# A selective-scan block between two gated feed-forward blocks: plain float32 value projection, one Softplus, deeper h and dbx, later sums, no hardware loop

## The chip, the cores and the metric

One NeuronCore of one Trainium2 chip runs the whole kernel. The metric is the device time of one execution in microseconds (us), the median over runs. TensorE, VectorE, ScalarE, GpSimd and SyncE each work through their own list of instructions in order and wait for each other on semaphores. In the profile they are PE (PEld is its weight load), DVE, ACT, POOL and SP.

## The reference, cut to what matters

`x` has shape (8, 2048, 512), all in float32. Three residual blocks follow each other: feed-forward, selective scan, the same feed-forward again.

```
def ffn(x):                       # W_r, W_k, W_v are 512 x 512
    x_prev = x shifted by one position, zeros first
    xr = mu_r * x + (1 - mu_r) * x_prev
    xk = mu_k * x + (1 - mu_k) * x_prev
    return sigmoid(xr @ W_r.T) * (square(relu(xk @ W_k.T)) @ W_v.T)

def attn(x):                      # N = 16 states, rank 64
    dt_r, Bm, C = split(x @ x_proj_w.T + x_proj_b)
    dt = softplus(dt_r @ dt_proj_w.T + dt_proj_b)
    h[l] = exp(dt[l] * A) * h[l-1] + dt[l] * x[l] * Bm[l]     # A = -exp(A_log)
    return sum over n of h[l, :, n] * C[l, n]

x = x + 0.5 * ffn(layernorm(x))
x = x + attn(layernorm(x))
x = x + 0.5 * ffn(layernorm(x))
```

## The kernel before

The 16384 positions are 32 chunks of T = 512, four to a batch. A chunk of x lies as four tiles of 128 positions x 512 channels; inside the blocks channels stand on the partitions, in DG = 4 groups of 128. Iteration i of the program works on several chunks at once, at different stages ("lags"): chunk i-1 is scanned, chunk i-2 (written as lag 2) is in its second feed-forward, chunk i in its first and in the projections, chunk i+1 (lag -1) begins.

An iteration is cut into PHASES = 64 phases, one for each pair of state n and channel group g. In phase p of the scanned chunk

- ScalarE first computes the decay `dec` = Exp(dt * A) of phase p+1 (AHEAD = 1) into one of two PSUM buffers,
- VectorE runs the scan of phase p (`tensor_tensor_scan`, L636) from `dec` and `dbx` into `h`, and then `sum_column` (L652), which adds h times C into x, for the unit SUM_LATER = 4 phases back,
- TensorE first turns h back into positions x channels (`turn_h`, L737: four 128 x 128 transposes into one of the two buffers of `h_tok`), in phase p for the unit of phase p-4. Unit v waits until unit v-2 has been summed, since it takes that unit's buffer,
- GpSimd computes `dbx` = u * B for all four groups of a state in one operation (`drive`, L468), one per four phases (a slot), and keeps the last column of h as `state`.

All other work is spread over the phases by `timetable`. ORDER lists the pieces that pass through a ring of four PSUM banks: T1, T2, Z (transposes of normalized x), K and R (key and gate projections of a feed-forward), V (value projection), P, C, D (projections of the scan block), each for four groups or tiles k. PE_COST gives each step of a piece its share of the 64 phases. A piece is read by ScalarE or VectorE from the phase in which TensorE fills its bank, plus LATER. For V that is 0: `gate_value` (L700) stands in VectorE's list in the phase in which TensorE's list fills the bank, if that phase has room. A T piece is read by two scaled copies of ScalarE (L551) and then mixed by VectorE (L686). `normalize` (L588) makes xn, in three places per chunk, from statistics of VectorE (L670, L679).

K and R are float32 matmuls, four steps per piece. V is split: ScalarE squares relu(k) and rounds it to fp32r (`key_high`, L559), GpSimd computes the rest `key_low` (L439), and TensorE adds up three products of high and low parts in fp32r, 12 steps per piece. Softplus is written as relu(d) + ln(1 + exp(-|d|)): Abs (L577), Relu (L579), Exp (L594), and for all four groups together Ln (L600), with the last addition on GpSimd (L433).

h and dbx hold two states each. The middle 28 iterations are a hardware loop of seven turns with four iterations each; there the waits compare with a value computed from the turn (`count`). The four iterations ahead of the loop and the four behind it are written out.

Of the kernel before, what the change touches and what calls it, by code (L numbers as in the profile page):

```python
# [6 lines left out]
F32R = mybir.dt.float32r  # L23
ALU = mybir.AluOpType
ACT = mybir.ActivationFunctionType

P = 128
T = 512
# [8 lines left out]
BG = 2  # L37

# [3 lines left out]
SUM_LATER = 4  # L42
# [3 lines left out]
def some(piece, lag, *ks):  # L46
# [7 lines left out]
ORDER = (some("K1", 0, 3) + some("R1", 0, 0, 1, 2, 3)  # L54
# [21 lines left out]
def timetable():  # L76
# [8 lines left out]
    begun_at, filled_at, read_at, split_at, normed_at = {}, {}, {}, {}, {}  # L85
# [20 lines left out]
    for p, k in in_turn:  # L106
        at = filled_at[p, k] + LATER[p[0]]
        for s in range(ACT_STEPS[p[0]]):
            at = place(act, at + (p[0] == "K" and s >= 1), p, k, s)
        read_at[p, k] = at  # L110
        if p == "D":
            at = place(act, at + 1, "E", k, 0)
        if (p, k) == ("D", DG - 1):
            at += LOGARITHMS
            act[at % PHASES].insert(0, (at // PHASES, "L", 0, 0))
            give_pool(at, "dt", 0)
        if p[0] == "K":
            split_at[p, k] = give_pool(at, "K" + p[1], k)
# [16 lines left out]
    check_order(begun_at, filled_at, read_at, split_at, normed_at)  # L135
# [3 lines left out]
def check_order(begun_at, filled_at, read_at, split_at, normed_at):  # L139
# [7 lines left out]
    for which in "12":  # L147
        assert begun_at["K" + which, 0] > max(read_at["T" + which, g] for g in range(DG)), ("K", which)
        assert begun_at["V" + which, 0] > max(split_at["K" + which, g] for g in range(DG)), ("V", which)
# [10 lines left out]
class Step:  # L160


    def __init__(self, i, turn, chunks):
        self.i, self.turn, self.chunks = i, turn, chunks
# [19 lines left out]
def macaron_kernel(nc, x, ident, wr_t, wk_t, wv_t, mu_r, mu_k, xp_t, xp_b, dt_t, dt_b, a_log, scratch, out):  # L184
# [3 lines left out]
    fills_per_chunk = len(ORDER)  # L188
    assert chunks % PER_BATCH == 0 and chunks >= 8 and (PER_BATCH * fills_per_chunk) % RING == 0

    with ExitStack() as ctx:  # L191
# [6 lines left out]
        rates = {}  # L198

        def sem(name, per_chunk=0):  # L200
            semaphore = ctx.enter_context(nc.semaphore(name))
            rates[semaphore.name] = per_chunk
            return semaphore

# [4 lines left out]

        w_v_high = sb("w_v_high", [P, DG, D])  # L210
        w_v_low = sb("w_v_low", [P, DG, D])
# [17 lines left out]
        relu = sb("relu", [P, DG, T])  # L229
        key_high = sb("key_high", [P, DG, T])  # L230
        key_low = sb("key_low", [P, DG, T])
# [9 lines left out]
        dbx = sb("dbx", [P, 2, DG, T])  # L241
        h = sb("h", [P, 2, DG, T])
        w_v_raw = h[:, 0]
# [13 lines left out]
        v_scaled = sem("v_scaled")  # L257
        v_high = sem("v_high")
        a_exp = sem("a_exp")
        x_in = [sem(f"x_in{b}", 4) for b in range(RING)]  # L260
        stored = sem("stored", 16)
        scratch_in = sem("scratch_in", 32)
        b_in = [sem(f"b_in{b}", 16 * N // BG // 2) for b in range(2)]
        filled = sem("filled", fills_per_chunk)
        done = [sem(f"done{b}", fills_per_chunk / RING) for b in range(RING)]
        bn_done = [sem(f"bn_done{k}", TT) for k in range(3)]
        stats_ready = [sem(f"stats_ready{k}", TT) for k in range(3)]
        small = [sem(f"small{k}", 4) for k in range(3)]
        normed = [sem(f"normed{k}", TT) for k in range(3)]
        turned = sem("turned", 2 * DG)  # L270
        carried = sem("carried", 4)
        squared = sem("squared", 2 * DG)
        rounded = sem("rounded", 2 * DG)
        key_split = sem("key_split", 2 * DG)
        x_added = sem("x_added", 2 * TT)
        exp_done = sem("exp_done", DG)
        log_done = sem("log_done", DG)
        dt_ready = sem("dt_ready", DG)
        u_ready = sem("u_ready", DG)
        dbx_ready = sem("dbx_ready", N)  # L280
        saved = sem("saved", N)
        dec_ready = sem("dec_ready", N * DG)
        scanned = sem("scanned", N * DG)
        h_turned = sem("h_turned", N * TT)
        summed = sem("summed", N * TT)

        def count(it, semaphore, value):

            if it.turn is None:
                return value if value > 0 else None
            assert value > 0 and rates[semaphore.name] > 0
            return it.turn * int(PER_BATCH * rates[semaphore.name]) + value
# [10 lines left out]
        def bank_filled(it, j, piece, k):  # L306

            return filled, count(it, filled, fills[j, piece, k] + 1)

        def read_through(it, j, piece, k):  # L310

            b = bank(j, piece, k)
            return done[b], count(it, done[b], fills[j, piece, k] // RING + 1)
# [25 lines left out]
        def _(sp):  # L339
            for dst, src in ((eye[:], ident), (mu[:, 0], mu_r), (mu[:, 1], mu_k), (b_x[:], xp_b),  # L340
                             (neg_a[:], a_log), (w_k[:], wk_t), (w_r[:], wr_t), (w_v_raw, wv_t), (w_x[:], xp_t),
                             (w_dt[0:RANK, :], dt_t), (w_dt[RANK:RANK + 1, :], dt_b)):
                sp.dma_start(dst, src).then_inc(weights_in, 16)
# [7 lines left out]
            def dram_chunk(tensor, it, j):  # L351
                chunk = tensor[j] if it.turn is None else tensor[it.turn * PER_BATCH + j]
                return chunk.rearrange("(t p) d -> p t d", p=P)

            def body(it):
                if it.has(3):
                    j = it.i - 3

                    sp.wait_ge(x_added, count(it, x_added, TT * (ffn_number(1, j) + 1)))
                    sp.dma_start(dram_chunk(out, it, j), xs[:, j % RING]).then_inc(stored, 16)  # L360
                    sp.wait_ge(stored, count(it, stored, 16 * (j + 1)))
                if it.has(-1):
                    j = it.i + 1
                    sp.dma_start(xs[:, j % RING], dram_chunk(x, it, j)).then_inc(x_in[j % RING], 16)
                if it.has(1):
                    for group in range(2, N // BG):

                        sp.wait_ge(dbx_ready, count(it, dbx_ready, N * (it.i - 1) + BG * (group - 1)))
                        load_b(it.i - 1, group)
                if it.has(0):  # L370
# [5 lines left out]
                    if (at := count(it, dbx_ready, N * j - BG)) is not None:  # L376
# [3 lines left out]
                    sp.wait_ge(scratch_in, count(it, scratch_in, 32 * (j + 1)))  # L380
                    load_b(j, 0)
                    if (at := count(it, dbx_ready, N * j)) is not None:
# [8 lines left out]
        def _(pool):  # L391
# [8 lines left out]
            pool.tensor_scalar(w_v_raw, w_v_raw, 0.25, None, ALU.mult).then_inc(v_scaled, 1)  # L400
            pool.wait_ge(v_high, 1)
            pool.tensor_tensor(w_v_low[:].bitcast(F32R), w_v_raw, w_v_high[:], ALU.subtract)
# [3 lines left out]
            def scale_and_shift(it, j, kind):  # L406

                pool.wait_ge(stats_ready[kind], count(it, stats_ready[kind], TT * (j + 1)))

                if (at := count(it, normed[kind], TT * j)) is not None:  # L410
# [5 lines left out]
                pool.wait_ge(small[kind], count(it, small[kind], 4 * j + 2))  # L416
                pool.tensor_tensor(rstd[:, kind], rstd[:, kind], minus_half[:], ALU.pow).then_inc(small[kind], 1)
                pool.wait_ge(small[kind], count(it, small[kind], 4 * j + 3))
# [10 lines left out]
            def step_sizes(it, j):  # L429

                for g in range(DG):
                    pool.wait_ge(log_done, count(it, log_done, DG * j + g + 1))
                    pool.tensor_tensor(dt[:, j % 2, g], dt[:, j % 2, g], relu[:, g], ALU.add).then_inc(  # L433
                        dt_ready, 1)

            def split_key(it, j, which, k):

                pool.wait_ge(rounded, count(it, rounded, DG * ffn_number(KIND[which], j) + k + 1))
                pool.tensor_tensor(key_low[:, k].bitcast(F32R), relu[:, k], key_high[:, k], ALU.subtract).then_inc(  # L439
                    key_split, 1)  # L440

            def driving_terms(it, j):


                if (at := count(it, dbx_ready, N * j)) is not None:
                    pool.wait_ge(dbx_ready, at)
                for g in range(DG):
                    pool.wait_ge(dt_ready, count(it, dt_ready, DG * j + g + 1))
# [393 lines left out]
```

## Time and profile before

| | |
|---|---|
| device time, median of 3 runs | 4710.54 us (4709.92 to 4711.08) |
| span of the profiled execution | 4708.3 us |
| its instructions | 62495 |
| busy: TensorE, VectorE, ScalarE, GpSimd | 86%, 95%, 63%, 75% |
| mean granted TensorE clock | 0.964 |
| HBM | 44 GB/s over the span |

The profile is of one execution; its span is from the first to the last instruction, 2.2 us below the median of the runs, so times from it are used as they are. Busy is the union of an engine's records. Neighbouring instructions of an engine overlap by 0.05 to 0.1 us, so the distance from start to start is shorter than the duration shown. A float32 matmul of 128 x 512 appears as two records, an fp32r one as one. TensorE's ends are modelled; its starts are better to go by.

### The profile page before, as it was taken

To read this page: it belongs to the slowest core of one execution; us is meant where nothing else is said; L and a number is where in the kernel's file an instruction comes from. 1 tells how busy PE (TensorE), PEld (TensorE's weight loads), DVE (VectorE), ACT (ScalarE), POOL (GpSimd) and SP (SyncE) were. 2 spreads that over 40 slices of the span, in tenths; PEclk is the share of its full clock that TensorE was granted. 3 is DMA by queue.
4 is the path that set the end of the run, shared out by engine and by line. 5 is a ranking of instruction groups with operands and counts; after the bars stand their busy time and mean duration, and the time that the engine had idled before them with its cause. 6 is when DMAs were issued, how large, how long until landed. Compare 5 with 4: busy or idle time off the path is not lost. (4 is left out here: it accounts for less than half of the span.)

```text
span 4708.3 us, 62495 instructions
## 1 busy us (share of the span) xinstructions
PE 4042.5 (86%) x17664; PEld 2490.8 (53%) x17664; DVE 4483.4 (95%) x5729; ACT 2977.6 (63%) x4899; POOL 3513.1 (75%) x2188
## 2 busy tenths in 40 slices
PE   5788988988988888988888888988988888988966
PEld 3455555555555555555555555555555555555544
DVE  1899999999999999999999999999999999999995
ACT  3566766656766666766666666666766666766653
POOL 2777787777887787777777777777877777877773
PEclk8799999999999999999999999999999999999978
DMA  1011111111110111110111110111110111110110
GB/s 67 27 41 46 50 50 37 41 50 46 50 50 28 51 50 46 50 51 28 50 46 49 51 46 32 50 46 51 50 46 32 50 46 50 50 46 32 41 41 23
DMA packets 73416, 210.50 MB, mean 45 GB/s; under 512 B 6273, under 2 KB 6529, under 8 KB 72642
## 3 DMA queue, kind: packets, MB, share of 16 engines
q1 hardware_dynamic: 73026, 205.98, 12.5%
q8 instruction: 162, 2.65, 0.2%
q14 instruction: 228, 1.87, 0.1%
HBM read 171.35 MB, written 34.60 MB: 44 GB/s over the span
## 5 line engine op out<-in xcount | busy, mean ns | idle before, releaser
L468 POOL TENSOR_TENSOR dbx<-u,b_all 128x2048 f32<-128x2048 f32 x512 | 2333.4, 4557 | 1.4 <-issue 1.2
L505 ACT ACTIVATE dec<-dt,neg_a 128x512 f32<-128x512 f32 x2048 | 1417.0, 692 | 1407.8 <-DVE h L636 1362.7
L636 DVE TENSOR_TENSOR_SCAN h<-dec,state,dbx 128x512 f32<-128x512 f32 x1536 | 1951.2, 1270 | 25.3 <-POOL state L452 11.1
L737 PEld LDWEIGHTS h_tok<-eye,h 128*128 128x128 f32 x8192 | 1011.6, 144 | 1452.5 <-issue 1147.4
L737 PE MATMUL h_tok<-eye,h 128*128 128x128 f32 x8192 | 1292.9, 282 | 504.3 <-DVE h L636 416.2
L652 DVE SCALAR_TENSOR_TENSOR xs<-h_tok,bc_tok,xs 128x512 f32<-128x512 f32 x2048 | 1484.1, 725 | 27.1 <-PE h_tok L737 24.1
L787 PE MATMUL ring<-mixed,w_k 128*128 128x512 f32 x2048 | 1016.2, 611 | 41.3 <-DVE mixed L686 41.3
L787 PE MATMUL ring<-w_r,mixed 128*128 128x512 f32 x2048 | 996.3, 595 | 0.0
L636 DVE TENSOR_TENSOR_SCAN h<-dec,dbx 128x512 f32<-128x512 f32 x512 | 618.4, 1208 | 14.4 <-ACT dec L505 12.7
L426 POOL TENSOR_TENSOR xs<-xs,gated 128x512 f32<-128x512 f32 x256 | 327.3, 1284 | 331.6 <-DVE gated L700 328.4
L787 PEld LDWEIGHTS ring<-mixed,w_k 128*128 128x128 f32 x2048 | 354.0, 197 | 268.3 <-issue 251.5
L439 POOL TENSOR_TENSOR key_low<-relu,key_high 128x512 fp32r<-128x512 f32 x256 | 325.7, 1278 | 169.3 <-ACT key_high L559 169.3
L787 PEld LDWEIGHTS ring<-w_r,mixed 128*128 128x128 f32 x2048 | 341.4, 191 | 196.0 <-issue 194.7
L551 ACT ACTIVATE mixed<-ring,one_mu 128x512 f32<-128x512 f32 x512 | 328.3, 683 | 143.5 <-PE ring L778 141.4
L686 DVE SCALAR_TENSOR_TENSOR mixed<-ring,mu,mixed 128x512 f32<-128x512 f32 x512 | 362.3, 740 | 42.4 <-ACT mixed L551 42.4
L452 POOL TENSOR_TENSOR state<-h,ones 128x4 f32<-128x4 f32 x510 | 102.9, 202 | 393.6 <-DVE h L636 393.2
L787 PE MATMUL ring<-w_v_high,key_high 128*128 128x512 f32 x1024 | 335.0, 429 | 22.8 <-DVE gated L700 22.8
L787 PE MATMUL ring<-w_v_low,key_high 128*128 128x512 f32 x1024 | 335.9, 432 | 0.0
L787 PE MATMUL ring<-w_v_high,key_low 128*128 128x512 f32 x1024 | 316.4, 417 | 0.0
L588 ACT ACTIVATE xn<-xs,shift,rstd 128x512 f32<-128x512 f32 x384 | 289.9, 803 | 38.0 <-POOL shift L419 38.0
L778 PE MATMUL ring<-eye,xn 128*128 128x128 f32 x1536 | 232.0, 284 | 88.1 <-ACT xn L588 52.3
L670 DVE BATCH_NORM_STATS2 stats<-xs 128x6 f32<-128x512 f32 x384 | 249.9, 679 | 26.4 <-POOL neg_a L404 26.1
(54 smaller groups left out, 3010.8 us busy)
## 6 DMA issues: line engine op xcount, KB each, us to landing
b_all<-scratch_b SPq DMA_DIRECT2D x256, 512.0 KB, 3.6
xs<-in_x SPq DMA_DIRECT2D x32, 1024.0 KB, 5.5
out_y<-xs SPq DMA_DIRECT2D x32, 1024.0 KB, 5.2
w_k<-in_wk_t SPq DMA_DIRECT2D x1, 1024.0 KB
w_r<-in_wr_t SPq DMA_DIRECT2D x1, 1024.0 KB
h<-in_wv_t SPq DMA_DIRECT2D x1, 1024.0 KB
scratch_b<-bc_t SPq DMA_DIRECT2D x64, 16.0 KB
w_x<-in_xp_t SPq DMA_DIRECT2D x1, 192.0 KB
```

Of the source, the lines that this page charges most:

```text
L426: pool.tensor_tensor(xs[:, j % RING, t], xs[:, j % RING, t], gated[:, t % 2], ALU.add).then_inc(x_added, 1)
L439: pool.tensor_tensor(key_low[:, k].bitcast(F32R), relu[:, k], key_high[:, k], ALU.subtract).then_inc(key_split, 1)
L468: pool.tensor_tensor(dbx[:, n % 2], u[:], b_n, ALU.mult).then_inc(dbx_ready, 1)
L505: act.activation(dec[:, unit % 2], dt[:, j % 2, g], ACT.Exp, scale=neg_a[:, g, n:n + 1]).then_inc(dec_ready, 1)
L551: ins = act.activation(mixed[:, step, k, 1:T + 1], src, ACT.Copy, scale=one_mu[:, step, k:k + 1])
L588: act.activation(xn[:, t], xs[:, j % RING, t], ACT.Identity, scale=rstd[:, kind, t:t + 1], bias=shift[:, kind, t:t + 1]).then_inc(normed[k ...
L636: dve.tensor_tensor_scan(h[:, n % 2, g], dec[:, unit % 2], dbx[:, n % 2, g], 0.0 if j % PER_BATCH == 0 else state[:, n, g:g + 1], ALU.mult ...
L652: dve.scalar_tensor_tensor(out=xs[:, j % RING, t], in0=h_tok[:, unit % 2], scalar=bc_tok[:, j % 2, t, N + m:N + m + 1], in1=xs[:, j % RING ...
L670: dve.bn_stats(stats[:, kind, step], xs[:, j % RING, step]).then_inc(bn_done[kind], 1)
L686: ins = dve.scalar_tensor_tensor(out=dst, in0=ring[:, b], scalar=mu[:, step, k:k + 1], in1=dst, op0=ALU.mult, op1=ALU.add)
L737: ins = pe.transpose(h_tok[:, unit % 2, g * P:(g + 1) * P], h[:, m % 2, g, t * P:(t + 1) * P], eye[:])
L787: ins = pe.matmul(dst[0:PROJ] if what == "P" else dst, stationary, moving, start=(step == 0), stop=(step == PE_STEPS[what] - 1))
```

## The change

The value projection becomes four steps of plain float32 per piece: `key_high`, `key_low` and the two halves of W_v go. Softplus becomes one activation of ScalarE, from the bank into dt. In the freed room h holds four states and dbx three, and the waits that free a place of them look back as far. SUM_LATER becomes 6. ORDER has all of K1 at the start of the iteration instead of one piece there and three at the end of the one before; PE_COST, ACT_STEPS, LATER and STATS_SLOT change with it. The order of the lists inside a phase (TensorE: turn_h, then the pieces) stays. All 36 iterations are written out, and every wait is for a constant (`after` in place of `count`).

```
-ORDER = (some("K1", 0, 3) + some("R1", 0, 0, 1, 2, 3)
+ORDER = (some("K1", 0, 0, 1, 2, 3) + some("R1", 0, 0, 1, 2, 3)
...
-         + some("T1", -1, 2) + some("V2", 2, 2) + some("T1", -1, 3) + some("V2", 2, 3)
-         + some("K1", -1, 0, 1, 2))
-PE_COST = {"T": 0.8, "Z": 0.5, "C": 0.3, "V": 0.25}
-PE_STEPS = {"T": 1, "Z": 1, "K": DG, "R": DG, "V": 3 * DG, "P": DG, "C": 1, "D": 1}
-ACT_STEPS = {"T": 2, "Z": 1, "K": 3, "R": 1, "V": 0, "P": 2, "C": 1, "D": 2}
-LATER = dict(T=0, Z=1, K=1, R=1, V=0, P=1, C=0, D=0, mix=1)
-LOGARITHMS = 4
-STATS_SLOT = 9
+         + some("T1", -1, 2) + some("V2", 2, 2) + some("T1", -1, 3) + some("V2", 2, 3))
+PE_COST = {"T": 0.8, "Z": 0.5, "C": 0.3}
+PE_STEPS = {"T": 1, "Z": 1, "K": DG, "R": DG, "V": DG, "P": DG, "C": 1, "D": 1}
+ACT_STEPS = {"T": 2, "Z": 1, "K": 2, "R": 1, "V": 0, "P": 2, "C": 1, "D": 1}
+LATER = dict(T=0, Z=1, K=1, R=1, V=0, P=1, C=0, D=1, mix=1)
+STATS_SLOT = 10
-SUM_LATER = 4
+SUM_LATER = 6
+H_DEEP = 4
+DBX_DEEP = 3
...
-            for i in range(-1, 3):
-                body(Step(i, None, chunks))
-            with eng.Fori(0, (chunks - PER_BATCH) // PER_BATCH) as turn:
-                for i in range(3, 3 + PER_BATCH):
-                    body(Step(i, turn, chunks))
-            for i in range(chunks - 1, chunks + 3):
-                body(Step(i, None, chunks))
+            for i in range(-1, chunks + 3):
+                body(Step(i, chunks))
...
-                if (at := count(it, scanned, DG * (N * j + n - 1))) is not None:
-                    pool.wait_ge(scanned, at)
-                if n >= 2:
-                    save_state(j, n - 2)
-                elif j > 0:
-                    save_state(j - 1, n - 2 + N)
+                if (at := after(DG * (N * j + n - DBX_DEEP + 1))) is not None:
+                    pool.wait_ge(scanned, at)
+                    save_state(*divmod(N * j + n - DBX_DEEP, N))
...
-                elif what == "D" and step == 0:
-                    act.activation(dt[:, j % 2, k], src, ACT.Abs)
                 elif what == "D":
-                    act.activation(relu[:, k], src, ACT.Relu).then_inc(free, 1)
+                    act.activation(dt[:, j % 2, k], src, ACT.Softplus).then_inc(free, 1)
...
-                    if (at := count(it, h_turned, TT * (N * j + n - 1))) is not None:
+                    if (at := after(TT * (N * j + n - H_DEEP + 1))) is not None:
                         dve.wait_ge(h_turned, at)
...
-                if (at := count(it, summed, N * TT * j + unit - 1)) is not None:
+                if (at := after(N * TT * j + unit - 1)) is not None:
                     pe.wait_ge(summed, at)
                 for g in range(DG):
                     ins = pe.transpose(h_tok[:, unit % 2, g * P:(g + 1) * P],
-                                       h[:, m % 2, g, t * P:(t + 1) * P], eye[:])
+                                       h[:, (N * j + m) % H_DEEP, g, t * P:(t + 1) * P], eye[:])
...
                 if piece[0] == "V":
-
-                    return ((key_low if part == 1 else key_high)[:, c, cols].bitcast(F32R),
-                            (w_v_low if part == 2 else w_v_high)[:, c].bitcast(F32R))
+                    return key[:, c, cols], w_v[:, c]
```

The timetable that follows from these constants has, in phases of an iteration: T2 filled in 18, 20, 23 and 26; V1 filled in 20, 23, 25 and 28 and gated in 21, 23, 25 and 28; P read in 46; D read in 49, 50, 50 and 51; T1 filled in 53, 55, 58 and 61; V2 filled in 55, 57, 60 and 63 and gated in 56, 57, 60 and 63. The additions A2.2 and A2.3 of GpSimd move to the first slot of the next iteration.

## Rows read from the trace of the kernel before

**Rows 1.** The page, busy time (share of the span) and instructions of each engine:

```profile
PE 4042.5 (86%) x17664; PEld 2490.8 (53%) x17664; DVE 4483.4 (95%) x5729; ACT 2977.6 (63%) x4899; POOL 3513.1 (75%) x2188
```

**Rows 2.** Stretches: length, busy time (instructions) by engine, granted clock, DMA, GB/s:

```profile
300.00:4500.00 4200.00, 3691.47 (x16375) 2273.57 (x16374) 4155.31 (x5305) 2747.49 (x4531) 3246.00 (x2014) 0.98 0.13 45
...
593.40:597.10 3.70, 1.28 (x5) 1.25 (x6) 3.70 (x6) 2.46 (x4) 0.09 (x1) 0.82 0.08 30
1100.00:1103.40 3.40, 0.96 (x7) 0.75 (x7) 3.40 (x6) 2.53 (x5) 3.40 (x4) 1.00 0.01 2
```

**Rows 3.** VectorE in order of time: start, us, what [idle before <- releaser]:

```profile
136.59 4.57 DVE L636 TENSOR_TENSOR_SCAN h<-dec,dbx 128x512 f32<-128x512 f32 x4 [12.69 <-ACT dec L505]
...
593.83 0.68 DVE L670 BATCH_NORM_STATS2 stats<-xs 128x6 f32<-128x512 f32 x1
594.43 1.26 DVE L636 TENSOR_TENSOR_SCAN h<-dec,state,dbx 128x512 f32<-128x512 f32 x1
595.61 0.72 DVE L652 SCALAR_TENSOR_TENSOR xs<-h_tok,bc_tok,xs 128x512 f32<-128x512 f32 x1
596.25 0.67 DVE L700 SCALAR_TENSOR_TENSOR gated<-gate,ring 128x512 f32<-128x512 f32 x1
596.85 1.27 DVE L636 TENSOR_TENSOR_SCAN h<-dec,state,dbx 128x512 f32<-128x512 f32 x1
598.04 0.72 DVE L652 SCALAR_TENSOR_TENSOR xs<-h_tok,bc_tok,xs 128x512 f32<-128x512 f32 x1
598.69 1.39 DVE L686 SCALAR_TENSOR_TENSOR mixed<-ring,mu,mixed 128x512 f32<-128x512 f32 x2
...
975.42 1.28 DVE L636 TENSOR_TENSOR_SCAN h<-dec,state,dbx 128x512 f32<-128x512 f32 x1 [3.02 <-POOL state L452]
```

**Rows 4.** VectorE's waits between 300 and 4500 us: total, times, longest:

```profile
DVE xs L652 <- PE h_tok L737: 15.7, 22, 2.3
```

**Rows 5.** Groups of instructions: busy us, mean ns of one | idle before:

```profile
L556 ACT ACTIVATE relu<-ring 128x512 f32<-128x512 f32 x256 | 149.7, 585 | 58.9 <-PE ring L787 58.7
L600 ACT ACT_TABLE_LOAD x32 | 41.1, 1283 | 0.6
L439 POOL TENSOR_TENSOR key_low<-relu,key_high 128x512 fp32r<-128x512 f32 x256 | 325.7, 1278 | 169.3 <-ACT key_high L559 169.3
L468 POOL TENSOR_TENSOR dbx<-u,b_all 128x2048 f32<-128x2048 f32 x512 | 2333.4, 4557 | 1.4 <-issue 1.2
```

**Rows 6.** TensorE in order of time:

```profile
595.82 1.11 PE L737 MATMUL h_tok<-eye,h 128*128 128x128 f32 x4 [2.98 <-DVE h L636]
...
606.85 0.65 PE L737 MATMUL h_tok<-eye,h 128*128 128x128 f32 x4 [1.12 <-DVE h L636]
607.34 1.02 PE L787 MATMUL ring<-mixed,w_k 128*128 128x512 f32 x2
608.20 0.60 PE L737 MATMUL h_tok<-eye,h 128*128 128x128 f32 x4
...
610.36 0.60 PE L737 MATMUL h_tok<-eye,h 128*128 128x128 f32 x4
...
1092.43 1.17 PE L787 MATMUL ring<-w_v_high,key_high 128*128 128x512 f32 x4
1093.44 0.60 PE L737 MATMUL h_tok<-eye,h 128*128 128x128 f32 x4
```

**Rows 7.** ScalarE in order of time, first copies of a T piece, then the Ln:

```profile
1085.09 0.19 ACT L517 COPY carry<-mixed 128x8 f32<-128x8 f32 x1
...
1085.56 0.69 ACT L551 ACTIVATE mixed<-ring,one_mu 128x512 f32<-128x512 f32 x1
1086.14 0.69 ACT L505 ACTIVATE dec<-dt,neg_a 128x512 f32<-128x512 f32 x1
...
1094.58 1.28 ACT L600 ACT_TABLE_LOAD   x1
1095.88 2.19 ACT L600 ACTIVATE dt<-dt 128x512 f32<-128x512 f32 x4
...
1099.38 0.69 ACT L505 ACTIVATE dec<-dt,neg_a 128x512 f32<-128x512 f32 x1
```

More of the change, by code:

```diff
@@ L267, in macaron_kernel @@
[L267 to L295, printed above, removed]
+        x_in = [sem(f"x_in{b}") for b in range(RING)]
@@ new lines, in macaron_kernel @@
+        stored = sem("stored")
+        scratch_in = sem("scratch_in")
+        b_in = [sem(f"b_in{b}") for b in range(2)]
+        filled = sem("filled")
+        done = [sem(f"done{b}") for b in range(RING)]
+        bn_done = [sem(f"bn_done{k}") for k in range(3)]
+        stats_ready = [sem(f"stats_ready{k}") for k in range(3)]
+        small = [sem(f"small{k}") for k in range(3)]
+        normed = [sem(f"normed{k}") for k in range(3)]
+        turned = sem("turned")
+        carried = sem("carried")
@@ L297, in ffn_number, with after @@
+        squared = sem("squared")
+        x_added = sem("x_added")
+        u_ready = sem("u_ready")
+        dbx_ready = sem("dbx_ready")
+        saved = sem("saved")
+        dec_ready = sem("dec_ready")
+        scanned = sem("scanned")
+        h_turned = sem("h_turned")
+        summed = sem("summed")
+        def after(value):
+            return value if value > 0 else None
         def ffn_number(kind, j):
@@ L306, in bank_filled @@
         def bank_filled(it, j, piece, k):
-            return filled, count(it, filled, fills[j, piece, k] + 1)
+            return filled, after(fills[j, piece, k] + 1)
         def read_through(it, j, piece, k):
             b = bank(j, piece, k)
-            return done[b], count(it, done[b], fills[j, piece, k] // RING + 1)
+            return done[b], after(fills[j, piece, k] // RING + 1)
         def transposed_before(it, phase):
@@ L427, in add @@
                     x_added, 1)
[L429 to L440, printed above, removed]
@@ L500, in decay @@
                 if n == 0:
-                    act.wait_ge(dt_ready, count(it, dt_ready, DG * j + g + 1))
-                if (at := count(it, scanned, N * DG * j + unit - 1)) is not None:
+                    act.wait_ge(*read_through(it, j, "D", g))
+                if (at := after(N * DG * j + unit - 1)) is not None:
                     act.wait_ge(scanned, at)
@@ L555, in read_bank @@
                 elif what == "K" and step == 0:
-                    act.activation(relu[:, k], src, ACT.Relu).then_inc(free, 1)
-                elif what == "K" and step == 2:
-                    act.wait_ge(squared, count(it, squared, DG * ffn_number(KIND[piece[1]], j) + k + 1))
-                    act.copy(key_high[:, k].bitcast(F32R), relu[:, k]).then_inc(rounded, 1)
+                    act.activation(key[:, k], src, ACT.Relu).then_inc(free, 1)
                 elif what == "K":
                     act.wait_ge(*read_through(it, j, piece, k))
-                    act.activation(relu[:, k], relu[:, k], ACT.Square).then_inc(squared, 1)
+                    act.activation(key[:, k], key[:, k], ACT.Square).then_inc(squared, 1)
                 elif what == "R":
@@ L575, in read_bank @@
                         free, 1)
-                elif what == "D" and step == 0:
-                    act.activation(dt[:, j % 2, k], src, ACT.Abs)
                 elif what == "D":
-                    act.activation(relu[:, k], src, ACT.Relu).then_inc(free, 1)
+                    act.activation(dt[:, j % 2, k], src, ACT.Softplus).then_inc(free, 1)
             def normalize(it, j, kind, t, phase):
                 if t == 0:
-                    act.wait_ge(small[kind], count(it, small[kind], 4 * (j + 1)))
-                    if (at := count(it, filled, transposed_before(it, phase))) is not None:
+                    act.wait_ge(small[kind], after(4 * (j + 1)))
+                    if (at := after(transposed_before(it, phase))) is not None:
                         act.wait_ge(filled, at)
@@ L645, in sum_column @@
                     dve.wait_ge(*read_through(it, j, "C", 0))
[L647 to L650 removed]
+                    dve.wait_ge(normed[2], after(TT * (j + 1)))
+                dve.wait_ge(h_turned, after(N * TT * j + unit + 1))
+                if (at := after(N * TT * j + unit - TT + 1)) is not None:
                     dve.wait_ge(summed, at)
@@ L671, in statistics @@
                 else:
-                    if (at := count(it, small[kind], 4 * j)) is not None:
+                    if (at := after(4 * j)) is not None:
                         dve.wait_ge(small[kind], at)
-                    dve.wait_ge(bn_done[kind], count(it, bn_done[kind], TT * (j + 1)))
+                    dve.wait_ge(bn_done[kind], after(TT * (j + 1)))
                     dve.memset(spare[:], 0.0)
@@ L696, in gate_value @@
                 dve.wait_ge(*read_through(it, j, "R" + which, k))
-                if (at := count(it, x_added, TT * ffn_number(KIND[which], j) + k - 1)) is not None:
+                if (at := after(TT * ffn_number(KIND[which], j) + k - 1)) is not None:
                     dve.wait_ge(x_added, at)
@@ L759, in fill_bank @@
                 if step == 0:
-                    if (at := count(it, done[b], f // RING)) is not None:
+                    if (at := after(f // RING)) is not None:
                         pe.wait_ge(done[b], at)
                     if what in "TZ":
-                        pe.wait_ge(normed[KIND[piece[-1]]], count(it, normed[KIND[piece[-1]]], TT * (j + 1)))
+                        pe.wait_ge(normed[KIND[piece[-1]]], after(TT * (j + 1)))
                     if what == "K" and k == 0:
```

171 lines of the change are left out of this document (59 added, 112 removed).

## The prediction

> **What bounds the kernel now.** I read the page's busy shares first: VectorE works 95% of the span, TensorE's record 86%, GpSimd 75%, ScalarE 63% [rows 1]. An average over the span hides the ends, so next came busy time by stretch [rows 2]: between 300 and 4500 us VectorE is busy 4155.3 of 4200 us. It sets the time of every chunk; the other engines only matter where they make it wait. Then I read its own order of work [rows 3]: a scan (1.27 us, the next instruction starts 1.19 after it) and a sum (0.72, 0.64 to the next start), so a bare phase is 1.83 us; mixes (0.66), gated values (0.59) and statistics (0.60) come on top. A chunk has 64 phases, 16 mixes, 8 gated values, 12 statistics and their aggregates: 117.1 + 10.6 + 4.7 + 7.2 + 1.3 = 141 us, which is the pace of the loop. The waits of that stretch [rows 4] (the first of five rows) hold only some 40 us in all, nearly all at the six turns of the hardware loop: at one of them VectorE idles 3.0 us before 975.42 [rows 3] and then twice on h_tok (2.3 the longest). So there is almost nothing left to win by deeper buffers, while each new wait of VectorE is paid in full.
>
> **What is removed.** (a) The loop is written out: VectorE's idle time between 300 and 4500 goes, 4200 - 4155.3 = 44.7 us, about 6 a turn. Bounds 0 and -45; I take -45, because the stretches that are already written out (before 560 us, after 4140) show no such gap. (b) ScalarE loses key_high and Abs, Relu, Exp and Ln of the step sizes, of the size of a reading of a bank (0.59 us x 768, less 128 Softplus), GpSimd loses key_low and the addition (1.28 us x 384) [rows 5]. Neither engine bounds the loop, so this is worth 0 there; it would cost nothing either if their cover went. It shortens the start, where the first scan at 136.6 us waited 12.7 us on ScalarE [rows 3], which first had K1 pieces of chunk 1 to read. Those leave the tail of ORDER: -5 to -15, I take -12. (c) A value group goes from three fp32r steps to one float32 step. Four fp32r records pass in 1.01 us (1092.43 to 1093.44), 0.25 each, so 0.76 a group; one float32 step is two records and 0.86 (607.34 to 608.20) [rows 6]. That is +0.1 x 32 = 3 us of TensorE per chunk, under its idle time.
>
> **What the sums' place does.** This is the main term. Transposes of h stay four phases behind the scans in TensorE's program, and h_tok stays two deep, so `turn_h` of unit v needs sum v-2. With sums four behind, that sum is in VectorE's phase p-2 for TensorE's phase p. With sums six behind it is in phase p itself. TensorE can no longer be ahead: its phase p begins after the sum of VectorE's phase p. That the wait binds exactly is seen where the scan bounds it now: scan ends 594.43 + 1.26 = 595.69, transpose starts 595.82 [rows 3, 6]. The sum ends 1.91 after its phase starts, so TensorE's phase starts at 2.04. A transpose unit takes 0.49 before the next step (0.43 where TensorE didn't idle), a float32 step 0.86, and the last one lands 1.02 after its start [rows 6].
>
> The new ORDER and costs (112.7 over 64 phases, 104.7 before) still put a gated value in the phase in which its bank is filled (LATER is 0 for V). Worked through the timetable:
> - V1.1, V1.3 and V2.3 are filled by the first step of their phase: 2.04 + 0.49 + 1.02 = 3.55, where VectorE is free at 1.83: 1.72 lost, three times.
> - V1.2 and V2.2 by the second step: 4.41, 2.58 lost, twice. V2.1, behind a mix: 1.92 lost. V1.0 and V2.0 come a phase later: 0.
> - Together 12.2 us per chunk. The queued work behind the gated value is the next scan, and everything of VectorE after it.
>
> ScalarE also takes T in the phase in which it is filled, and in its queue the next decay stands behind it; `dec` stays two deep, so a decay must be done two phases after the scan that freed it. T2.0: with TensorE 0.8 behind by then, landing at 2.04 + 0.84 + 0.49 + 0.60 = 3.97, two small carries 0.48, the copy 0.58, the decay 0.69 and the wake-up 0.03 [rows 7]: 5.75, needed at 3.66: 2.0 lost. T1.0 likewise 1.3; T1.2 and T1.3 0.7 each for their mixes. Together 4.7.
>
> K, R, P and normalization: a phase with two float32 steps takes TensorE 2.16 (608.20 to 610.36 [rows 6]) against 1.83, so it falls 0.33 behind in each and gets 0.5 back in a phase of one step. From the start over the landing and the reading (0.59, overlapped by 0.1) to the decay, 2.04 + 2.31 + 0.48 + 0.72 = 5.55 stands against three phases, 5.50: no slack, and the lag is paid. Following the queues through phases 0 to 48 gives 0.5, 0.7, 0.5 (K1, R1), 0.3 and 1.3 (K2.3 with the Z normalization), 0.1, 1.1 and 0.2 (P, N1, R2.2): 4.7. Bounds for this paragraph and the one above: 0 (slack that I don't see) and twice the sum.
>
> **Softplus.** Ln needs a table load before it and Exp one after, 32 of each, 1283 ns [rows 5]. They now hide: from 1094.58 to 1099.38 ScalarE does no decay [rows 7], in phases where VectorE has two extra operations. Softplus is log(1+exp); no row shows where it lives, and by the nearest row (Ln) it is not with Exp. The four now fall in phases 49, 50, 50 and 51, with an Exp decay between: six loads a chunk. From the decay of phase 49: 0.69, then load and Softplus 1.92, load and decay 1.99, load and two Softplus 2.43, load and decay 1.99, load and Softplus 1.92, load and decay 1.99: 12.9 us. It may start 1.30 after scan 48 starts, so scan 53 starts at 14.2 instead of 9.15: 5.1 lost. ScalarE reaches this 1.9 us late, behind R2.2 and C, of which 0.2 is counted above: 6.8. VectorE has nothing extra in phases 43 to 54, so no cover. Bounds 0 (in Exp's table) and 6.8.
>
> The Trainium skill (ScalarE: Activation LUTs, What ACT_TABLE_LOAD costs) adds a drain of some 1380 ns to each switch. This trace disagrees: from the load at 1094.58 to the Ln at 1095.88 are 1.30 us [rows 7]. By the rule six drains would be 8.3 us more a chunk, about 255 in all, an estimate from that page.
>
> **The clock.** TensorE's gaps grow to 2 to 3 us about nine times per chunk. Of the 70 gaps of 2 to 3 us in the loop about half stand at a fall to the lower level (1.2 GHz): around the 2.98 us gap before 595.82 [rows 6] the granted clock is 0.82 on average, around a gap of 2.44 us at 1100 it stays 1.00 [rows 2]. Each fall makes about a float32 step longer, some 1 us. Bounds 0 and 9 us a chunk; I take 4.
>
> **Queues passed.** A2.2 and A2.3 now stand behind drive 0 of the next iteration, and SP's store, x load and the next b loads wait for them. GpSimd has 1.28 + 4.56 us there [rows 5], the store lands in about 5; dbx is two groups ahead by then, so 0. Statistics two phases later: 0.
>
> **Sum.** 12.2 + 4.7 + 4.7 + 6.8 + 4 = 32.4 us per chunk. Twenty-nine iterations have it all; the first with scans about half, the last two 0.85 and 0.35: 30.7 x 32.4 = 995. The profiled execution has span 4708.3, 2.2 below the median of the runs. 4708 + 995 - 45 - 12 + 2 = 5648. I take 5600, since the queues worked by count some lateness twice.
>
> **Rivals.**
> - The waits at T, K and R and the clock's share come out half (-6.7 us a chunk of 13.4, -205): 5400. For it: stalls give TensorE time to catch up. Within the forecast's own range, 5400 to 5800 (0.62 for it all).
> - Softplus shares Exp's table: 5600 - 6.8 x 30.7 = 5390. The two loads a chunk of now would go as well, at no gain. Against it: Ln. 0.08, and 0.10 for other sums between 5150 and 5400.
> - TensorE stays at the lower level for long stretches, since its busy share falls from 86% [rows 1] to some 72%, and in the stretch with 0.82 it was busy 1.28 of 3.70 us [rows 2]: every value wait gains 0.9 to 1.8: 5800 to 6100. 0.12. The skill's drain would end there too, 5855, at 0.02 of these.
> - Only the tables are paid, because banks are filled early enough: 4708 + 6.8 x 31 - 57 = 4860. Against it: `turn_h`'s semaphore. 0.05.
> - Other side: slack in VectorE's queue covers all waits and the written-out loop alone counts: 4653. It decides below 57 / 30.7 = 1.9 us of stall per chunk; three gated values alone exceed that, and VectorE has 1% idle. 0.03, with what the measurement can't tell (0.2%, 9 us).
>
> So the range is 5300 to 5850; outside are some 0.2. Faster 0.02, same 0.01, slower 0.97.
>
> **What would show it.** VectorE's busy time about as before (4480) in a span 900 us longer, share 80%. Before the gated value at its line some 350 us of idle on TensorE's ring bank; before scans some 450 us on ScalarE's dec; almost none on h_tok or dbx. About 190 table loads instead of 64 (one in the preamble apart). TensorE waiting on the sum, not the scan, hundreds of times. The first scan near 125 us. Wrong: TensorE's transposes starting ahead of the sum of the same phase, or Softplus with no load.

## The result, and the profile after

The changed kernel takes 5691.2 us (5687.3 to 5695.4, 4 runs) against 4710.8 for the kernel before: ratio 1.207, 95% interval 1.204 to 1.211. It is 980 us slower. The profiled execution has a span of 5693.6 us. The page's busy shares, and the stretch that holds the full iterations (columns as in [rows 1, 2]):

```profile
PE 4458.2 (78%) x16640; PEld 2361.8 (41%) x16640; DVE 4541.9 (80%) x5729; ACT 2784.5 (49%) x4382; POOL 3013.4 (53%) x1802
```

```profile
300.00:5500.00 5200.00, 4117.81 (x15541) 2176.99 (x15539) 4249.80 (x5352) 2597.28 (x4086) 2815.77 (x1677) 0.95 0.10 37
```

VectorE has the same 5729 instructions as in [rows 1] and is busy 58 us longer; ScalarE and GpSimd are busy for less time than before, TensorE for more. The other 920 us are idle time of VectorE. Where it waits in that stretch (total, times, longest):

```profile
DVE h L530 <- ACT dec L427: 491.6, 377, 2.9
DVE gated L595 <- PE ring L680: 374.2, 181, 5.4
DVE mixed L581 <- ACT mixed L465: 72.8, 68, 1.6
DVE xs L547 <- PE h_tok L632: 2.4, 3, 0.8
```

The wait of [rows 4] is down to 2.4 us, and three others, which hold 939 of the 950 us of idle, stand in its place. What the transposes of TensorE wait for over the span, first in the kernel before, then after:

```profile
PE h_tok L737 <- DVE h L636: 416.2, 301, 4.0
...
PE h_tok L632 <- DVE xs L547: 1165.6, 861, 3.7
```

Before, a transpose that waits mostly waits for a scan (L636); now it waits 861 times on VectorE's sum (L547). First TensorE, then VectorE, in phases 23 to 28 of one iteration (V1.1 to V1.3; compare [rows 3, 6]):

```profile
2062.84 0.66 PE L632 MATMUL h_tok<-eye,h 128*128 128x128 f32 x4 [0.98 <-DVE xs L547]
2063.33 1.02 PE L680 MATMUL ring<-w_v,key 128*128 128x512 f32 x2
2064.20 0.60 PE L671 MATMUL ring<-eye,xn 128*128 128x128 f32 x4
2067.07 0.81 PE L632 MATMUL h_tok<-eye,h 128*128 128x128 f32 x4 [2.27 <-DVE xs L547]
2067.67 3.43 PE L680 MATMUL ring<-w_v,key 128*128 128x512 f32 x4
```

```profile
2060.87 1.28 DVE L530 TENSOR_TENSOR_SCAN h<-dec,state,dbx 128x512 f32<-128x512 f32 x1
2062.06 0.73 DVE L547 SCALAR_TENSOR_TENSOR xs<-h_tok,bc_tok,xs 128x512 f32<-128x512 f32 x1
2064.40 0.69 DVE L595 SCALAR_TENSOR_TENSOR gated<-gate,ring 128x512 f32<-128x512 f32 x1 [1.61 <-PE ring L680]
...
2073.30 0.69 DVE L595 SCALAR_TENSOR_TENSOR gated<-gate,ring 128x512 f32<-128x512 f32 x1 [3.23 <-PE ring L680]
...
2083.82 0.69 DVE L595 SCALAR_TENSOR_TENSOR gated<-gate,ring 128x512 f32<-128x512 f32 x1 [1.68 <-PE ring L680]
```

The scan of a phase starts at 2060.87, its sum ends at 2062.79, the transposes of the same phase start at 2062.84, the value step behind them at 2063.33, and it lands at 2064.35. VectorE waits 1.61 us for it. Over 28 full iterations the waits average 1.61, 3.04 and 1.67 us at V1.1 to V1.3, and 1.81, 2.54 and 1.61 at V2.1 to V2.3. The tables, in phases 49 to 53 (ScalarE, then VectorE):

```profile
2133.03 1.28 ACT L488 ACT_TABLE_LOAD   x1
2134.33 0.60 ACT L488 ACTIVATE dt<-ring 128x512 f32<-128x512 f32 x1
2134.94 1.28 ACT L427 ACT_TABLE_LOAD   x1
2136.24 0.69 ACT L427 ACTIVATE dec<-dt,neg_a 128x512 f32<-128x512 f32 x1
2136.95 1.28 ACT L488 ACT_TABLE_LOAD   x1
```

```profile
2133.05 1.28 DVE L530 TENSOR_TENSOR_SCAN h<-dec,state,dbx 128x512 f32<-128x512 f32 x1 [0.93 <-ACT dec L427]
...
2136.96 1.28 DVE L530 TENSOR_TENSOR_SCAN h<-dec,state,dbx 128x512 f32<-128x512 f32 x1 [1.99 <-ACT dec L427]
...
2141.46 1.28 DVE L530 TENSOR_TENSOR_SCAN h<-dec,state,dbx 128x512 f32<-128x512 f32 x1 [2.57 <-ACT dec L427]
...
2145.28 1.28 DVE L530 TENSOR_TENSOR_SCAN h<-dec,state,dbx 128x512 f32<-128x512 f32 x1 [1.89 <-ACT dec L427]
```

The page's groups count the loads: 94 ahead of Softplus and 94 ahead of Exp, where [rows 5] had 32 and as many again. The three long waits behind them are 6.45 us, and 0.93 stands ahead of them.

```profile
L488 ACT ACT_TABLE_LOAD x94 | 120.6, 1283 | 1.7
L427 ACT ACT_TABLE_LOAD x94 | 120.6, 1283 | 1.6
```

### The profile page after: what moved, and what is told of

Its sections match the earlier page's. It is cut to its first block and busy times, and to the rows that moved or that the text cites. A ratio compares the mean times of both kernels' runs of the same rounds, so it can differ in the third digit from the quotient of the medians.

```text
span 5693.6 us, 50867 instructions
## 1 busy us (share of the span) xinstructions
PE 4458.2 (78%) x16640; PEld 2361.8 (41%) x16640; DVE 4541.9 (80%) x5729; ACT 2784.5 (49%) x4382; POOL 3013.4 (53%) x1802
## 5 line engine op out<-in xcount | busy, mean ns | idle before, releaser
L632 PE MATMUL h_tok<-eye,h 128*128 128x128 f32 x8192 | 1371.1, 293 | 1166.2 <-DVE xs L547 1165.6
L427 ACT ACTIVATE dec<-dt,neg_a 128x512 f32<-128x512 f32 x2048 | 1381.5, 687 | 795.0 <-DVE h L530 791.0
L547 DVE SCALAR_TENSOR_TENSOR xs<-h_tok,bc_tok,xs 128x512 f32<-128x512 f32 x2048 | 1487.7, 727 | 2.6 <-PE h_tok L632 2.6
L680 PE MATMUL ring<-w_v,key 128*128 128x512 f32 x2048 | 1077.8, 640 | 0.0
L595 DVE SCALAR_TENSOR_TENSOR gated<-gate,ring 128x512 f32<-128x512 f32 x256 | 175.4, 685 | 476.0 <-PE ring L680 476.0
L581 DVE SCALAR_TENSOR_TENSOR mixed<-ring,mu,mixed 128x512 f32<-128x512 f32 x512 | 364.3, 745 | 118.4 <-ACT mixed L465 116.8
L680 PEld LDWEIGHTS ring<-w_v,key 128*128 128x128 f32 x2048 | 371.9, 209 | 200.2 <-issue 200.2
L470 ACT ACTIVATE key<-ring 128x512 f32<-128x512 f32 x256 | 152.8, 597 | 523.3 <-PE ring L680 523.3
L355 POOL TENSOR_TENSOR rstd<-mean_var,eps 128x4 f32<-128x4 f32 x96 | 19.4, 202 | 649.5 <-DVE mean_var L574 649.5
L477 ACT ACTIVATE gate<-ring 128x512 f32<-128x512 f32 x256 | 152.5, 596 | 353.7 <-PE ring L680 352.3
L671 PE MATMUL ring<-eye,xn 128*128 128x128 f32 x1536 | 255.6, 304 | 45.7 <-ACT xn L497 45.7
```

Of the source, the lines that this page charges most:

```text
L427: act.activation(dec[:, unit % 2], dt[:, j % 2, g], ACT.Exp, scale=neg_a[:, g, n:n + 1]).then_inc(dec_ready, 1)
L547: dve.scalar_tensor_tensor(out=xs[:, j % RING, t], in0=h_tok[:, unit % 2], scalar=bc_tok[:, j % 2, t, N + m:N + m + 1], in1=xs[:, j % RING ...
L581: ins = dve.scalar_tensor_tensor(out=dst, in0=ring[:, b], scalar=mu[:, step, k:k + 1], in1=dst, op0=ALU.mult, op1=ALU.add)
L595: dve.scalar_tensor_tensor(out=gated[:, k % 2], in0=gate[:, k], scalar=1.0, in1=ring[:, b], op0=ALU.add, op1=ALU.mult).then_inc(done[b], 1)
L632: ins = pe.transpose(h_tok[:, unit % 2, g * P:(g + 1) * P], h[:, (N * j + m) % H_DEEP, g, t * P:(t + 1) * P], eye[:])
L671: ins = pe.transpose(dst[:, t * P:(t + 1) * P], xn[:, t, cols], eye[:])
```

## The experiments

Three theories stood against each other: A, that the sums' place holds TensorE behind VectorE, with the tables as a second, smaller cause; B, that plain float32, depth or length of the program costs the time; C, that the tables are the main cause.

**Sums four behind.** `-SUM_LATER = 6` `+SUM_LATER = 4` in the kernel after.

> The kernel after, with SUM_LATER = 4 in place of 6 and nothing else. Theory A (the sums' place locks TensorE behind VectorE's sum of the same phase; that costs some 25 us a chunk, the table loads 5 to 7): all waits on a value's ring bank and most on T, K and R go, what is left is the tables': 4710 + 31 x 5.1 to 6.8 less the loop and the start (57) = 4810 to 4860. Theory B (plain float32 V, the written-out program or the deeper buffers cost the time): still above 5400. Theory C (the tables are the main cost): above 5400 too.

Measured 4845.0 us (2 runs, ratio to before 1.029, 1.027 to 1.031). One constant gives back 846 of the 980 us; B and C fall as main causes. VectorE's waits between 300 and 4500 us:

```profile
DVE h L530 <- ACT dec L427: 92.3, 94, 2.6
DVE h L530 <- PE h_tok L632: 57.0, 22, 2.6
DVE xs L547 <- PE h_tok L632: 17.2, 59, 0.6
DVE gated L595 <- PE ring L680: 1.6, 7, 0.4
```

The wait for value banks falls from 374 us (between 300 and 5500 us) to 2. The first two rows are nearly all the tables': the 22 waits that the profile puts down to h_tok all stand at the scan of phase 52, last 2.6 us like the ones put down to `dec` there, and end as a decay behind a table load lands.

**Sums five behind.** `-SUM_LATER = 6` `+SUM_LATER = 5`.

> The kernel after, with SUM_LATER = 5. Theory A: TensorE's phase p now follows the sum of VectorE's phase p-1, so it begins 0.21 us after VectorE's phase instead of 2.04: a value whose bank is filled by the first step costs 0 (1.72 of 1.83), one filled by the second 0.75: at most 2 us a chunk for V, 1 for T, K and R, and the tables' 5 to 7: 4850 to 4950, much nearer to sums four behind than to six. Theory B: above 5400. If the cost grew evenly with the distance it would lie half way, near 5270.

Measured 4910.1 us (1 run), inside the expected range. The step from four to five costs 65 us, that from five to six 781. The cost is a threshold: up to five, TensorE's phase can begin ahead of VectorE's sum of the same phase. VectorE's wait for value banks, 300 to 4500 us:

```profile
DVE gated L595 <- PE ring L680: 27.5, 21, 1.5
```

**No table loads.** The output is changed: dt = exp(d).

```
-                    act.activation(dt[:, j % 2, k], src, ACT.Softplus).then_inc(free, 1)
+                    act.activation(dt[:, j % 2, k], src, ACT.Exp).then_inc(free, 1)
```

> The kernel after, with Exp in place of Softplus for the step sizes (dt = exp(d), so the output is another one): the same activation in the same place, but no table load. Theory A: 6.8 us a chunk go, 30.7 chunks: 5691 - 210 = 5480, 5460 to 5540. Theory C (tables are the main cost): below 5200. If ScalarE's loads were hidden behind the waits on TensorE: 5690.

Measured 5564.4 us (1 run), 127 less than after. That is the right sign and well short of the 210 expected. VectorE's wait on decays, 300 to 5500 us, falls by 104 from 491.6, and that for value banks doesn't fall:

```profile
DVE h L530 <- ACT dec L427: 387.3, 322, 2.8
DVE gated L595 <- PE ring L680: 381.7, 183, 5.5
```

**Sums four behind and no table loads.** Both edits (dt = exp(d) again).

> The kernel after, with SUM_LATER = 4 and Exp in place of Softplus (dt = exp(d), another output). Theory A: both causes are away, what is left is what the rest of the change is worth, the loop and the start: 4640 to 4670, faster than before (4711). Theory B: above 5400, or at least well above 4711 by what float32, depth and length cost.

Measured 4701.6 us (10 runs, ratio 0.998, 0.997 to 0.999). Between this and the first run the six loads are worth 143 us, 4.7 us a chunk over 30.7. It is faster than before by 0.2% only, 32 to 62 us short of what I expected. Its VectorE is idle for 46 us between 300 and 4500 us, about as long as that of the kernel before (44.7), though there is no loop. The two longest waits:

```profile
DVE xs L547 <- PE h_tok L632: 29.0, 110, 0.7
DVE h L530 <- ACT dec L427: 5.9, 29, 0.3
```

**The kernel before, written out.** The `Fori` and the separate ranges of `program` become one Python loop over all iterations.

> The kernel before, with all 36 iterations written out and nothing else. My prediction took 45 us off for this: 4666, with VectorE's idle time between 300 and 4500 us down from 45 us to a few. Rival: the turns' gaps are not the loop's, or the length of the program costs as much elsewhere: 4700 to 4711. The run with sums four behind and no table loads (4702) says that either this or the plain float32 step is worth less than I took.

Measured 4676.7 us (4 runs, ratio 0.993, 0.992 to 0.995): 32 us faster than the runs of before beside it (4708.5), not 45. VectorE is busy 4185.4 of the 4200 us between 300 and 4500, so its idle time there falls by 30 of the 44.7 us; the prediction had taken all of it. What waits are left (the two longest):

```profile
DVE h L631 <- POOL dbx L463: 5.6, 8, 2.4
DVE xs L647 <- PE h_tok L732: 3.5, 13, 0.4
```

**The same with plain float32 V.** Before, written out, with the changed kernel's value projection:

```
-PE_COST = {"T": 0.8, "Z": 0.5, "C": 0.3, "V": 0.25}
-PE_STEPS = {"T": 1, "Z": 1, "K": DG, "R": DG, "V": 3 * DG, "P": DG, "C": 1, "D": 1}
+PE_COST = {"T": 0.8, "Z": 0.5, "C": 0.3}
+PE_STEPS = {"T": 1, "Z": 1, "K": DG, "R": DG, "V": DG, "P": DG, "C": 1, "D": 1}
...
-                    return ((key_low if part == 1 else key_high)[:, c, cols].bitcast(F32R),
-                            (w_v_low if part == 2 else w_v_high)[:, c].bitcast(F32R))
+                    return key[:, c, cols], w_v[:, c]
```

> The kernel before, written out, and with the value projection in plain float32 (four steps instead of twelve, no key_high and key_low); sums four behind, Softplus in its old form, h and dbx two deep. If float32 V costs nothing (the prediction's term c), it equals the run that is only written out, within 10 us. If it is what the run of 4702 lost, it is 30 to 50 us slower than that run, with the loss in VectorE's waits for transposed h.

With `key_high` ScalarE's third step of a K piece goes too (ACT_STEPS of K from 3 to 2), and V now takes 32 instead of 24 of the timetable's cost, so that all pieces shift by a phase or so.

Measured 4842.5 us (4 runs, ratio 1.029, 1.027 to 1.031), 166 us more than with fp32r, far outside both expectations. VectorE waits, 300 to 4500 us:

```profile
DVE xs L625 <- PE h_tok L710: 91.9, 171, 1.8
DVE h L609 <- ACT dec L485: 25.8, 37, 1.1
DVE gated L673 <- PE ring L758: 8.7, 18, 1.1
```

In this ORDER (three of K1 at the end of the iteration before) float32 V with its timetable is not free. The trace shows where: 96 us of VectorE's waits over the run stand at phases 43 to 46, where D3 and R2.3 pass. One of them, followed back from VectorE (last line) over TensorE to ScalarE (first line):

```profile
1971.12 0.58 ACT L539 ACTIVATE gate<-ring 128x512 f32<-128x512 f32 x1
1971.76 1.12 PE L755 MATMUL ring<-dt_r,w_dt 65*128 65x512 f32 x2 [1.25 <-ACT gate L539]
...
1973.36 0.75 DVE L625 SCALAR_TENSOR_TENSOR xs<-h_tok,bc_tok,xs 128x512 f32<-128x512 f32 x1 [0.92 <-PE h_tok L710]
```

The new places put the normalizations of N1 among the readings of the D pieces. ScalarE's decays start 2.3 us apart there (1.6 in the run with fp32r), where a bare phase of VectorE is 1.83. ScalarE reads R2.2 late, TensorE waits for that bank, and its transposes come late. No run tests this by itself.

**Gated values two phases later.** The kernel after, `LATER` with `V=2` in place of `V=0`, sums six behind.

> The kernel after, with LATER = 2 for V, so that a gated value stands two phases behind the filling of its bank in VectorE's list. The sums stay six behind. Theory A: only the waits on a value's bank go, 12.2 us a chunk: 5691 - 375 = 5316; of that up to a third may come back at T and K, since TensorE catches up less: 5316 to 5440. If these waits only stood in for others (ScalarE's or TensorE's pace): above 5600.

Measured 5282.2 us (1 run), 409 less than after and 34 below the expected range. The waits for value banks between 300 and 4500 us are gone, that on decays stays (396.9 us in the kernel after in the same stretch):

```profile
DVE h L530 <- ACT dec L427: 397.7, 293, 2.9
DVE mixed L581 <- ACT mixed L465: 77.6, 105, 1.6
```

Over the whole spans the waits for value banks fall from 476.0 to 81.0 us and those on decays from 518.5 to 485.4, while those of the mixes rise from 116.8 to 131.2. So moving the gated values alone is worth 409 us, and only some 14 of it come back at T.

**Softplus in one place.** Before, written out. The old form's places D.1, E and the addition go; four Softplus stand where the logarithms stood:

```
-LOGARITHMS = 4
+LOGARITHMS = 9
...
-                    act.activation(dt[:, j % 2, k], src, ACT.Abs)
-                elif what == "D":
-                    act.activation(relu[:, k], src, ACT.Relu).then_inc(free, 1)
+                    act.copy(dt[:, j % 2, k], src).then_inc(free, 1)
...
-                    act.wait_ge(exp_done, count(it, exp_done, DG * j + g + 1))
-                    act.activation(dt[:, j % 2, g], dt[:, j % 2, g], ACT.Ln, bias=1.0).then_inc(log_done, 1)
+                    act.wait_ge(*read_through(it, j, "D", g))
+                    act.activation(dt[:, j % 2, g], dt[:, j % 2, g], ACT.Softplus).then_inc(dt_ready, 1)
```

> A candidate: the kernel before, written out, with Softplus as one activation, but all four of a chunk together and in place, in phase 53, where the logarithms stood: the banks are copied to dt first, and there are two table loads per chunk instead of six. Theory A: the loads hide there as they did (0), ScalarE and GpSimd lose work that bounds nothing: the same as the run that is only written out, 4650 to 4670, and ahead of both kernels. If Softplus itself costs, wherever it stands: 4800 or more.

Measured 4674.2 us (4 runs, ratio 0.993, 0.992 to 0.995). That is 4 us above the expected range. It beats both kernels and equals the run that is only written out (4676.7): Softplus itself costs nothing, its place does.

**Two deep, sums four behind.** The run of 4702 with `H_DEEP = 2` and `DBX_DEEP = 2` (dt = exp(d)).

> The kernel after with SUM_LATER = 4 and Exp in place of Softplus (another output), and with h and dbx two deep as before (H_DEEP = DBX_DEEP = 2). With four and three deep it took 4702. The kernel before, written out and with plain float32 V, took 4842, 166 more than with fp32r. If the depth is what hides float32's longer steps in the kernel after: about 4840. If it is where K1 stands in ORDER: 4700 to 4710, and depth is worth nothing once the sums are four behind.

Measured 4701.3 us (1 run). Depth is worth nothing with the sums four behind, and it isn't what spares this layout the 166 us of float32.

**The change with both causes mended.** Sums four behind, and after the D pieces

```
+        if (p, k) == ("D", DG - 1):
+            at += SOFTPLUS
+            act[at % PHASES].insert(0, (at // PHASES, "L", 0, 0))
```

with SOFTPLUS = 5, a copy of each bank to dt, and the four Softplus in place.

> The kernel after, right output, with both causes mended: SUM_LATER = 4, and the four Softplus of a chunk together, in place, in phase 56, where VectorE has a value to gate and a mix beside the scan and the sum. Two table loads a chunk instead of six. Theory A: as with Exp, 4700 to 4715; if two loads and four Softplus in a row (4.8 us) are not quite covered, up to 2 us a chunk more, 4760.

Measured 4712.1 us (10 runs, ratio 1.001, 1.000 to 1.002). As expected: with both mended the change is worth nothing measurable.

**K1 at the head.** The kernel of 4674 with `some("K1", 0, 0, 1, 2, 3)` in ORDER, STATS_SLOT = 10, LOGARITHMS = 5.

> A candidate: the kernel before, written out, with fp32r V, the four Softplus together (phase 56) and all of K1 at the start of the iteration as in the change. The run with K1 as before took 4674. The start should get shorter by the 20 us that the kernel after's first scan is earlier (115 against 137): 4655. If the new timetable brings waits for filled banks: 4700 to 4850.

Measured 4743.3 us (4 runs, ratio 1.008, 1.006 to 1.009): 69 more, not 20 less. The first scan is only 5 us earlier (125.9 against 130.8). Most of the new wait is on decays (29 times between 300 and 4500 us, about once an iteration).

```profile
DVE h L601 <- ACT dec L487: 44.8, 29, 1.6
DVE xs L617 <- PE h_tok L702: 19.1, 53, 0.8
```

All these waits on decays stand at the scan of phase 58, behind the second load of the Softplus group in phase 56 (ScalarE, then VectorE):

```profile
1951.77 1.28 ACT L487 ACT_TABLE_LOAD   x1
1953.07 0.69 ACT L487 ACTIVATE dec<-dt,neg_a 128x512 f32<-128x512 f32 x1
1953.79 1.22 DVE L601 TENSOR_TENSOR_SCAN h<-dec,dbx 128x512 f32<-128x512 f32 x1 [1.64 <-ACT dec L487]
```

In this timetable VectorE has one extra operation in phases 56 and 57. With both causes mended it had four there, and waited 3.8 us in all at that scan. So most of the new wait is the group's place: in the new timetable few of VectorE's extra operations lie over it. No run moved the group alone.

**Two deep, sums six behind.** The kernel after with `H_DEEP = 2` and `DBX_DEEP = 2`.

> The kernel after with h and dbx two deep (H_DEEP = DBX_DEEP = 2), sums six behind and Softplus as in the change. With h two deep the first scan of a state needs the last transposes of the state but one before it, which under theory A start only after the sum of the phase just ahead: 0.13 + 0.65 + 0.05 us after the sum's end, so some 0.8 us at each of 16 states, 13 us a chunk where nothing covers it: 5691 + up to 400; some of that takes the place of waits at V and K, so 5850 to 6090. If depth is worth nothing here either: 5690.

Measured 5930.7 us (1 run), 240 more than after. A wait of the scan on transposed h appears between 300 and 5500 us, beside one that the profile puts down to issue; both stand at first scans of a state:

```profile
DVE h L530 <- issue: 149.1, 103, 3.1
DVE h L530 <- PE h_tok L632: 136.2, 66, 4.2
```

The room is needed only because the sums are six behind; it makes up for a part of what they cost. Which of the two depths does it was not taken apart.

## Why the prediction held, and where it missed

- **The bound.** Held. VectorE sets the pace and pays for each wait. Beyond the waits it is 58 us longer busy; with 629 waits in that stretch it is some 0.09 us each. That fits the overlap of 0.05 to 0.1 us between neighbouring instructions, lost at a wait, but was not tested by itself. The prediction left this out.
- **The sums' place.** Held as mechanism, shown by the first run: 846 us against 25.6 us (its terms for V, T, K, R and the clock) x 30.7 = 786. Gated values: the six averages above add up to 12.3 us an iteration against 12.2; five of them lie within 0.11 us of the 1.72, 1.92 and 2.58 that were worked out, and V1.2 with 3.04 lies 0.46 above. The T, K, R and clock terms, 13.4 x 30.7 = 411 us, stand against the other 437 (846 less 409). The scan of phase 20, behind T2.0, waits 1.99 us on average (2.0 worked out). The 3.23 of V1.2 has the granted clock at the lower level ahead of it: four records of the value projection take 3.43 us (from 2067.67) where the next four take 1.88, and TensorE's next transposes come late. These stretches of the kernel after (columns as in [rows 2]) are the phases of V1.2 and those behind it:

```profile
2067.10:2070.90 3.80, 3.80 (x8) 1.82 (x9) 2.97 (x4) 0.88 (x2) 3.80 (x1) 0.55 0.00 0
2070.90:2076.00 5.10, 2.36 (x9) 1.01 (x7) 2.70 (x4) 0.00 (x0) 2.09 (x4) 1.00 0.27 103
2076.50:2082.30 5.80, 5.80 (x19) 2.91 (x19) 5.59 (x7) 3.15 (x5) 3.47 (x1) 0.71 0.00 0
```

- **The tables.** The step held: six loads, as worked out. The term of 6.8 us a chunk (209 us) was mis-sized: 143 us with the sums four behind, 127 with six. The prediction added ScalarE's lateness of 1.9 us to the tables. That lateness stays without the loads: the scans of phases 48 and 50 wait 1.45 and 0.95 us on average with them and without them. The waits of phases 51 to 53 fall from 6.5 us an iteration to 1.25 in the run without loads, by 5.2, near the prediction's 5.1 for the tables alone (157 us); about 1 us of it comes back elsewhere, most at the scan of phase 4. The drain of some 1380 ns that the Trainium skill (ScalarE: Activation LUTs, What ACT_TABLE_LOAD costs) adds to each switch isn't seen: from the load at 2134.94 to the decay at 2136.24 are 1.30 us.
- **The clock.** Counted as 4 us a chunk. The spans' mean granted clock falls from 0.964 to 0.933, and with the sums four behind it is 0.973. Its own price was not measured apart; it goes with the sums' place. The rival in which TensorE stays at the lower level for long stretches falls: between 300 and 5500 us the granted clock is 0.95 (0.98 before).
- **Float32 V at 0.** Missed. In the changed layout with both causes away the time is 4701.6, 25 above the written-out kernel before, though its first scan is 23 us earlier (115.1 against 138.1): some 48 us. That is float32 and the new ORDER together, which no run takes apart; VectorE's short waits stand in phases 1 to 4, where K1 passes, and 48 to 52, where D and R2.3 do. In the layout of before float32 costs 166. "Under its idle time" was an average over the chunk; what pays is the single phases that the new timetable fills.
- **The loop.** Right in sign, 32 us instead of 45. **The start.** The first scan comes at 115.2 us, 21.4 earlier (12 predicted).

```profile
115.20 4.57 DVE L530 TENSOR_TENSOR_SCAN h<-dec,dbx 128x512 f32<-128x512 f32 x4 [0.18 <-ACT dec L427]
```

- **The sum.** It came to 5648; the 48 us taken off "since the queues worked by count some lateness twice" had no row behind them, and 5691 lies on the other side. The misses partly cancel, and part of the closeness is luck: the tables were put 66 us too high (82 with six behind) and the sums' place 60 too low, the loop's gain was put 13 too high, and start, float32 and ORDER together came to +25 where -12 was counted.
- **Rivals.** The one on the other side needed less than 1.9 us of stall a chunk; the gated values alone have 409 / 30.7 = 13. That the T, K, R and clock terms come out half is ruled out by the 437 us. That Softplus shares Exp's table is ruled out by the loads, and that only the tables are paid by the run with the sums four behind. Why float32 costs 166 us in one layout and the whole new layout only some 48 is shown only in part: depth is excluded, and in the changed layout N1 is done before the D pieces come (phases 45 and 46 against 49 to 51). K1's place, STATS_SLOT and the form of Softplus differ as well, and none was tried alone with float32.

## What to carry to other kernels

Where a program's lists are written by hand, follow each buffer of two places around: moving its consumer back by two phases moved its producer back as well, and all that stands behind the producer in its queue. One phase cost 65 us and the next 781, so look for the point from which a consumer of the same phase can only wait. Deeper buffers elsewhere soften such a chain (by 240 us here) but don't cure it. A function with a table of its own costs by how often it alternates with the other function on ScalarE, so put its calls side by side, at a place where the bound engine has extra work.

## What the runs showed that was not expected

- A wait costs VectorE little beyond its idle time: when the values were gated later, its idle time fell by 404 us and its busy time by 9 (4541.9 to 4532.6).
- A few phases can hold most of a loss. In the layout of before with float32 V, phases 43 to 46 hold 96 us of waits; with K1 at the head, one scan of each iteration holds 46.
- Softplus sits in another table than Exp (188 loads of 1283 ns where they alternate, two a chunk where they don't), and four Softplus with their two loads hide as the four Ln did.
- Writing the loop out took most of VectorE's idle time at the turns away and raised nothing else that could be seen: the profiled instructions of the kernel before go from 62495 to 53883.
